# Loops over pairs of graphs written out, and three unread matmuls ahead of the transposes of y

**Trace summary.** One profiled execution on the slowest core, in us unless ns is written; L12 is line 12 of the kernel. 1 busy time (PEld: TensorE's weight loads), 2 busy tenths in 40 slices (PEclk: granted clock), 3 DMA queues, 4 the chain that ended last, 5 costly groups with the idle time before them and its releaser, 6 DMA issues.

```text
span 1695.6 us, 53128 instructions
## 1 busy us (share of the span) xinstructions
PE 1506.8 (89%) x16642; PEld 1292.2 (76%) x16642; DVE 1317.2 (78%) x4145; ACT 1225.8 (72%) x3569; POOL 1079.0 (64%) x1259
## 2 busy tenths in 40 slices
PE   4999999956898899998999888999989999999885
PEld 3888888846777787887788777778778788787774
DVE  5555555555888888888888888888888888888884
ACT  4555555515787888888878788887788888888874
POOL 3333433324666777777777777777667777777764
PEclk9999999977999999999999999999999999999998
DMA  5444444324787667777767677776766777776765
GB/s 182 141 146 145 136 136 136 124 75 82 140 152 147 143 147 154 155 161 157 151 145 151 146 148 156 154 154 142 152 145 142 154 152 161 160 158 144 152 115 112
DMA packets 599202, 243.98 MB, mean 144 GB/s; under 512 B 545906, under 2 KB 562290, under 8 KB 599154
## 3 DMA queue, kind: packets, MB, share of 16 engines
q1 hardware_dynamic: 599154, 243.38, 63.0%
HBM read 75.52 MB, written 33.55 MB: 64 GB/s over the span
## 4 chain that ended last, share of the span: by engine, by line
PE 18%; POOL 18%; issue 14%; ACT 11%; SPq 8%; DMA 5%; DVE 3%; POOLq 1%; ACTq 0%; DVEq 0%
POOL prob L846 9%; SPq L773 7%; PE ps_g L1105 6%; ACT prob L918 5%; DMA pt<-prob 5%; PE ps_o L1156 5%; POOL ot L851 3%; ACT prob L926 2%; PE ps_g L1179 2%; POOL out_t L817 2%; PE ps_g L1123 2%; POOL v L835 2%; POOL bias L807 2%; PE ps_g L1092 1%; ACT h2t L890 1%
## 5 line engine op out<-in xcount | busy, mean ns | idle before, releaser
L846 POOL TENSOR_TENSOR prob<-prob 128x512 f16<-128x512 f32 x512 | 599.6, 1188 | 238.1 <-ACT prob L926 229.1
L918 ACT ACTIVATE prob<-a,least 128x256 f32<-128x256 f32 x1024 | 511.0, 505 | 79.2 <-POOL prob L846 55.1
L1006 DVE CUSTOM_DVE_ANT_0 a<-ps_s,bias 128x256 f32<-128x256 f32 x1024 | 377.6, 418 | 38.6 <-PE ps_s L1137 38.1
L1105 PE MATMUL ps_g<-h2t,attn_hi 128*128 128x256 f32 x2048 | 350.0, 295 | 0.6 <-DVE h2t L980 0.6
L926 ACT ACTIVATE prob<-prob 128x512 f16<-128x512 f32 x512 | 310.5, 624 | 48.3 <-DMA pt<-prob 48.3
L1014 DVE TENSOR_REDUCE nonzero<-a 128x2 f32<-128x512 f32 x512 | 334.6, 680 | 2.9 <-issue 1.8
L1105 PEld LDWEIGHTS ps_g<-h2t,attn_hi 128*128 128x128 f32 x2048 | 298.8, 200 | 3.8 <-DVE h2t L980 1.0
L1156 PE MATMUL ps_o<-pt,v 128*32 128x256 f16 x6144 | 188.0, 276 | 32.5 <-DMA pt<-prob 32.5
L1105 PE MATMUL ps_g<-h2t,attn_lo 128*128 128x256 f32 x1024 | 213.7, 292 | 0.0
L918 ACT ACTIVATION_READ_ACCUMULATOR prob<-a,least 128x1 f32 x1024 | 198.4, 194 | 2.6 <-issue 2.6
L1156 PEld LDWEIGHTS ps_o<-pt,v 128*32 128x32 bf16 x6144 | 158.8, 98 | 52.1 <-issue 39.7
(11 more groups left out here) (108 smaller groups left out, 2553.1 us busy)
## 6 DMA issues: line engine op xcount, KB each, us to landing
x_in<-in_x SPq DMA_DIRECT2D x32, 512.0 KB, 4.3
out_t_scratch<-out_t SPq DMA_DIRECT2D x32, 512.0 KB, 3.0
h<-in_x SPq DMA_DIRECT2D x32, 512.0 KB, 5.1
out_t<-out_t_scratch SPq DMA_DIRECT2D x32, 512.0 KB, 4.2
out<-result SPq DMA_DIRECT2D x64, 256.0 KB, 2.3
adj_t_in<-in_adj_t SPq DMA_DIRECT2D x32, 256.0 KB, 3.2
adj_in<-in_adj SPq DMA_DIRECT2D x32, 256.0 KB, 5.2
pt<-prob SPq DMA_TRANSPOSE x512, 3.2
```

The lines of the kernel that those rows point to most:

```text
L846: pool.tensor_tensor(prob16[:, h % 4, 1], prob[:, h % PROBS], prob16[:, h % 4, 0], ALU.subtract).then_inc(p_lo_ready, 1)
L918: op = act.activation(prob[:, h % PROBS, t], a[:, h % AS, t], ACT.Exp, bias=least[:, h % AS, t:t + 1], scale=-1.0, accum_out=row_sum[:, u, ...
L1006: op = dve.tensor_tensor_reduce(a[:, h % AS, t], ps_s[:, h % QUAD, t], bias[:, u, t], -1.0, BIG, ALU.add, ALU.min, least[:, h % AS, t:t + 1])
L1105: op = pe.matmul(ps_g[:, QK_BANK[t], w * N:(w + 1) * N], (attn_hi, attn_lo)[s][:, w * KT + k, t * P:(t + 1) * P], h2t[:, m, k], start=((s, ...
```

**Old kernel.**

| | before |
|---|---|
| profiled execution | 1697.39 us, span 1695.6 us |
| TensorE (PE) busy, weight loads (PEld) | 1506.8 us (89%), 1292.2 us (76%) |
| VectorE (DVE), ScalarE (ACT), GpSimd (POOL) busy | 1317.2 us (78%), 1225.8 us (72%), 1079.0 us (64%) |
| mean granted TensorE clock | 0.97 of full speed |
| main DMA queue | 599154 packets, 243.38 MB, 63.0% of 16 engines' time |
| instruction queues q8 and q14 | 25 packets, 0.41 MB and 23 packets, 0.19 MB |
| transposes of y (L1079) on PE | 256, idle before them 79.4 us, most of it until VectorE's result (L1039), 59.8 us |

**Reference program.**

```python
h = relu(layernorm(x))
W = expert_w[argmax(h.mean(axis=1) @ router_w + router_b)]      # one expert a graph
out = adj @ (h @ W)
y = relu(batchnorm_of_expert(out))                              # sums over all graphs of the expert
x = x + y
h = relu(layernorm(x))
q, k, v = split_heads(h @ Wq.T), split_heads(h @ Wk.T), split_heads(h @ Wv.T)   # 16 heads of 32
a = q @ k.T * 512 ** -0.5 + (adj + adj)
p = softmax(where(any(a != 0), a, -inf))
x = x + merge_heads(p @ v) @ Wo.T
```

**Patch.** Every loop over pairs becomes a Python loop, so that each pair has its own instructions and each wait a constant. Ahead of `y_back(0)` of each graph from the third on, three matmuls are issued that multiply weights already in SBUF into `ps_r`, a PSUM bank whose content is not read before it is written again.

```diff
                 pair(0, False)
-                with hinted(pe, 1, PAIRS - 1) as i:
+                for i in range(1, PAIRS - 1):
                     pair(i, False)
                 pair(PAIRS - 1, True)
...
+FILLERS = 3
...
         frame(None, None, (0, 0), None)
         pair(0, False)
-        with hinted(eng, 1, PAIRS - 1) as i:
+        for i in range(1, PAIRS - 1):
             pair(i, False)
         pair(PAIRS - 1, True)
...
     @block.tensor
     def _(pe):
+        def keep_clock(b):
+
+            wait_past(pe, scale_copied, 2 * (b - 1))
+            for n in range(FILLERS):
+                pe.matmul(ps_r[:], attn_hi[:, 0, 0:P], attn_hi[:, n], start=True, stop=True)
+
         def y_back(i, u, t):
             b = 2 * i + u
+            if t == 0 and (not isinstance(i, int) or b > 1):
+                keep_clock(b)
             pe.wait_ge(y_ready, b + 1)
             wait_past(pe, result_ready, NT * (b - 2) + t + 1)
```

More of the change, by code:

```diff
@@ L250, in _ @@
                 pair(0, False)
-                with hinted(sp, 1, PAIRS - 2) as i:
+                for i in range(1, PAIRS - 2):
                     pair(i, False)
@@ L318, in _ @@
                 pair(0, False)
-                with hinted(pool, 1, PAIRS - 1) as i:
+                for i in range(1, PAIRS - 1):
                     pair(i, False)
@@ L372, in _ @@
                 pair(0, False)
-                with hinted(act, 1, PAIRS - 1) as i:
+                for i in range(1, PAIRS - 1):
                     pair(i, False)
@@ L479, in _ @@
                 pair(0, False)
-                with hinted(dve, 1, PAIRS - 1) as i:
+                for i in range(1, PAIRS - 1):
                     pair(i, False)
```

**After the run.** Run time went up by 1.2%.

The change makes the kernel slower: 1722.34 us, the median of 4 runs (1721.12 to 1723.9), against 1702.13 us (4 runs) for the kernel before on the same chips; the ratio is 1.0119, 95% interval [1.0099, 1.0139], or 20.2 us. The profiled execution has a span of 1719.3 us against 1695.6 us.

A forecast was written before the change was run, and what follows sets the result against it. No engine is full in phase two; a chain of waits between GpSimd's splits, ScalarE, the transposing DMAs and TensorE sets the time. Fillers +3, loops -3 and code +2 gave 1705.5 us, range 1690 to 1727.

The forecast's parts named there:

- term of 2 us: Instruction queues in written-out loops: about 3.2 MB instead of 0.60 MB could hold up transposing DMAs, 0 to 8 us, entered as +2.
- Loops -3: All loops over pairs: writing them out removes register arithmetic and 14 back edges per phase, gaining at most 3 us.
- Fillers +3: Ahead of each first y transpose: 0.7 us delay, mostly absorbed at the products with v; +3 us in all.
- the sum over the graphs: Products with v: roughly one graph in three at slow clock, 2 us gained if kept up, else up to 7 us lost.
- The rival: Strongest way to a slower end: the 0.7 us passes whole into all 30 graphs, 21 us, 1725 us; slower overall 0.40.

**Why the prediction was right or wrong.**

The direction that came out (slower, by 20.2 us, 1722.34 us) was given a chance of 0.40, the largest of the three, and the time lies in the range of 1690 to 1727 us. The likeliest time, 1705.5 us and "no measurable change", was 17 us too low, and each of the three terms of its sum was mis-sized: code, loops and fillers (the three unread matmuls of each graph). That the time still lies in the range owes something to the range's width of 37 us and to errors of opposite sign.

**The main cause, which the prediction had as a term of 2 us.** Written out, TensorE's code is streamed from HBM all along, and that is the largest cost of the change. With TensorE's loops alone written out the kernel took 1726.81 us against 1698.67 us, +28.1 us. The prediction said of the code only that it "could hold up some transposing DMAs: 0 to 8 us". Its estimate of the volume, 3.2 MB, was right (3.11 MB); the size of the effect was wrong. It set the bytes of the code beside those of the whole kernel (3.1 of 246 MB), but the code of TensorE comes in single packets of 16 KB that take 1.1 us on their DMA engine, where a packet of the transposing DMAs takes 18 ns. With seven loops of two turns on TensorE, which keep register waits but fetch about half of that code, the cost was 16.9 us, of which 6.7 us are stalls of TensorE, mostly where a new loop begins. Graphs of that execution with two or more packets of code took 41.4 us and those with at most one 39.7 us, and the two graphs of a second turn that fetched its code again took 41.6 and 41.0 us. That fetching TensorE's code causes the loss is shown by these runs.

That it acts through transposing DMAs held up behind the 16 KB packets is not shown to the same degree. For it: of the transposing DMAs' packets that took over 250 ns, 1125 of 1654 coincide with code with TensorE alone written out, against 154 of 696 before; TensorE's wait for those DMAs is 48.6 against 32.5 us there; and SyncE's issues of them over 2 us are 22 against 10. Against its being the whole: with all loops written out that wait is only 36.7 us, and in the changed kernel 32.1 us, where executions with TensorE's program unchanged have 28.6 to 34.1 us. No run made a 16 KB packet of another kind; copies that went as 2.1 MB in packets of 1 KB cost nothing (1699.8 against 1700.12 us).

The Trainium skill, "Runtime: NRT & Kernel Launch", section "Instruction fetch mechanics", says that an engine's instructions are refilled in blocks of 16 KiB by a DMA queue of its own and that the cost of a block boundary is mostly hidden; the trace agrees on the block for TensorE (other engines' packets are of 8 KB here), and differs on the cost: 28.1 us for 109 more blocks, or 0.26 us for each. The Trainium skill, "DMA: Bandwidth & Descriptors", section "Queues, rings and completion order", says that a DMA engine switches between its queues only at packet boundaries. By that a small packet behind a block of code would wait about a microsecond; the trace agrees, with 967 packets of 256 bytes that took over 1 us and overlap such a block, with TensorE alone written out.

**"Loops -3": the gain was real and larger.** Removing register arithmetic and back edges was to give at most 3 us, because a transposing DMA takes SyncE 1.25 us in the loop and in the part already written out. For SyncE this was read rightly (1.24 us after the change), but it was made to stand for the other engines too, and there it failed: with all loops but TensorE's written out the kernel took 1688.19 us against 1698.67 us, 10.5 us less, with 3981 fewer instructions (53128 to 49147). In it ScalarE's idle time ahead of the exponentials fell from 79.2 to 60.5 us, and TensorE's wait for GpSimd's result ahead of the output projection from 27.2 to 17.0 us. Which of the removed instructions lay on the path was not followed up.

**"Fillers +3": too low.** The prediction held that the fillers' 0.7 us a graph would vanish in the wait for a transposing DMA in two graphs of three, and that the clock was worth only 2 us. Much did vanish: with the fillers alone, 21 us of added work, that wait fell from 32.5 to 18.3 us. But the kernel took 1711.68 us against 1698.72 us, +13.0 us. The step that failed is the sum over the graphs. One graph in three was taken to run at the lower clock behind the idle time, at up to 7 us for all of them; the trace of the kernel before has the lower level in 15 of 30, so by the same step up to 10 us. The 14 us that vanished leave 7 of the 21, and what made up the rest is open: TensorE's other work took 10.5 us longer in the profiled execution, but up to 7 us of such a difference comes up between executions in which TensorE's program is the same. A fall of the clock by the fillers is not shown (0.962 to 0.964 against 0.963 to 0.969). With six fillers in the written-out kernel they cost 24.5 us of their 42. The statement that a kept clock is worth little at this place held: with the fillers moved into the idle time the clock rose from 0.963 to 0.977, and the products' wait for the DMAs grew from 36.7 to 67.2 us, so the kernel took 1718.58 us, where it took 1711.19 us without fillers.

**The rival.** The strongest slower way was priced at 1725 us: the fillers' 21 us passed on whole. The measured time is near it by luck, as the cause was another. The fillers pass on 13.0 us alone, and about 8 us on top of the written-out loops (20.2 less 12.5, from two comparisons, so good to some 5 us). The whole change adds up as +28.1 for TensorE's loops and -10.5 for the others', together 17.6 where 12.5 was measured for all loops, and then the fillers. The difference of 5 us is within what the three measurements leave open (some 7 us).

**What to carry to other kernels.**

Writing a loop out isn't free of traffic: look at the instruction queues in the profile, and at how long one of their packets takes beside one of the transfers that an engine waits for; the share of the bytes says little. Where many small DMA packets (a transposing DMA) are what an engine waits for, try to keep the loop on the engine with the most instructions and to write out those of the others, which here took 10.5 us off. Before putting a few microseconds down to the clock or to a wait in a single trace, look how far two executions of an unchanged program differ in it: here by 7 us of TensorE's busy time. Before adding work to hold a clock up, look at what ends the stage behind it: if it is a DMA, a faster TensorE only waits longer, and work ahead of a path without idle time is paid for.

**What was not expected of the hardware.**

- The loop of fourteen turns wasn't fetched again at each turn: in the kernel before, q8 carried 15 packets between 400 and 1600 us, the last of them at 560 us, and 105 with TensorE written out. Of the seven loops of two turns, one fetched its code again in its second turn.
- Main-queue packets of the same bytes took 63.0% of the DMA engines' time before and 67.6% with all loops written out, for 3.1 MB of code against 0.6 MB; 2.1 MB more in packets of 1 KB left it at 63.1% and the time unchanged.
- Three more matmuls next to each other ahead of an idle stretch did not keep the clock up (0.962 to 0.964, against 0.963 to 0.969 without them); the same three inside it did (0.977 to 0.979).
